# Causal self-attention of a decoder layer: probabilities turned by VectorE in 32x32 blocks, scores and weighing on tiles of TensorE's array

### Which function is being tuned?

```python
qkv = inputs @ W_qkv
q, k, v = jnp.split(qkv, 3, axis=-1)          # heads: (b, l, 16, 64)
score = jnp.einsum('bihd,bjhd->bijh', q, k) / D ** 0.5
mask = jnp.tril(jnp.ones((l, l), dtype=score.dtype))[None, :, :, None]
masked_score = score * mask + 1e+30 * (mask - 1.0)
wmat = jax.nn.softmax(masked_score, axis=2)
out = jnp.einsum('bijh,bjhd->bihd', wmat, v).reshape(b, l, H * D)
```

### What does the change do?

Scores: queries and keys are kept as plain fp32, one head on rows 0 to 63 and the other on rows 64 to 127, and each head's matmul contracts over its 64 rows only. The two heads of a tile are issued in turn, into two PSUM tensors. The mask is added in two parts of 64 rows for each head. ScalarE alone now moves the projections out of PSUM.

Probabilities: GpSimd multiplies them by the reciprocal sums in place; VectorE turns them in 32x32 blocks. After that a row of 32 partitions holds keys of one quarter for 32 queries, so the values are copied by 16 DMAs per pair such that every quarter of partitions holds all four quarters of the values. The weighing then contracts over 32 rows at a time: for each key tile 4 quarters of keys (q) x 4 groups of queries (a, on the row quarters) x 2 heads (on the column halves), into four PSUM banks.

```diff
-        qs = sb("qs", [P, 2, 2, L], F32R)
-        k1 = sb("k1", [P, 2, 2, L], F32R)
-        k2 = sb("k2", [P, 2, 2, L], F32R)
+        qs = sb("qs", [P, 2, L])
+        ks = sb("ks", [P, 2, L])
+        vrep = sb("vrep", [P, 2, 4, LT, P])
+        prob = sb("prob", [P, 2, 1920])
...
+            def spread_values(k, par):
+                sp.wait_ge(v_ready, 2 * k + 2)
+                for q in range(4):
+                    for a in range(4):
+                        sp.dma_start(vrep[32 * a:32 * a + 32, par, q],
+                                     v[32 * q:32 * q + 32]).then_inc(v_in, 16)
...
+            def shares(n, t):                                    # GpSimd
+                for h in range(2):
+                    if h == 0:
+                        pool.wait_ge(inv_ready, 8 * n + t + 1)
+                        pool.sem_inc(passed, 1)
+                    at = prob[:, h, PROB_AT[t]:PROB_AT[t] + (t + 1) * P]
+                    pool.tensor_scalar(at, at, inv[:, t, h:h + 1], None, ALU.mult).then_inc(pn_ready, 1)
...
+            def scores(n, par, t):                               # TensorE
...
+                wait(pe, p_ready, 16 * n + (0 if t < 2 else 2 * t - 2 if t < 4 else 2 * t))
+                width, base = (t + 1) * P, (t % 2) * 512 if t < 4 else 0
                 for c in range((width + 511) // 512):
-                    pe.matmul(S[s % 2][:, cols], q, k2[:, par, h, cols], start=True, stop=False)
-                    mm = pe.matmul(S[s % 2][:, cols], q, k1[:, par, h, cols], start=False, stop=True)
+                    n_cols = min(width - 512 * c, 512)
+                    at = slice(base + 512 * c, base + 512 * c + n_cols)
+                    keys = slice(512 * c, 512 * c + n_cols)
+                    for h in range(2):
+                        rows = slice(h * D, h * D + D)
+                        pe.matmul(S[h][:, at], qs[rows, par, t * P:(t + 1) * P], ks[rows, par, keys],
+                                  start=True, stop=True)
+                for part in range(2):
+                    for h in range(2):
+                        rows = slice(h * D, h * D + D)
+                        mm = pe.matmul(S[h][:, base + t * P:base + (t + 1) * P], identq[rows, part], maskq[rows, part],
+                                       start=False, stop=True, skip_group_check=True)
...
-            def transposes(n, s, fresh=False):
...
-                        mm = pe.transpose(TP[bank][:, (j - j0) * P:(j - j0 + 1) * P],
-                                          prob[:, s % 4, j * P:(j + 1) * P], ident[:, :])
...
+            def weigh(n, par, c, tiles):
+                for k in tiles:
+                    first = max(k - 4 * c, 0)
+                    for q in range(4):
+                        for a in range(4):
+                            rows = slice(32 * a, 32 * a + 32)
+                            for h in range(2):
+                                mm = pe.matmul(O[h * D:(h + 1) * D, a, first * 32:P],
+                                               vrep[rows, par, q, k, h * D:(h + 1) * D],
+                                               turned[c][rows, h, k, q, first:, :].rearrange("p t j -> p (t j)"),
+                                               start=(k == 0 and q == 0), stop=(k == 4 * c + 3 and q == 3))
-                for j in keys:
-                    i0 = max(0, j - 4 * c) * P
-                    for h in range(2):
-                        mm = pe.matmul(OP[h * D:(h + 1) * D, i0:512], v[:, par, j, h * D:(h + 1) * D],
-                                       pt[c][:, h, j, i0:512], start=(j == 0), stop=(j == 4 * c + 3))
...
+            def iteration(n, par, first, last):                  # TensorE
+                project(n, par, K1)
+                project(n, par, Q1)
+                scores(n, par, 2)
+                scores(n, par, 3)
...
+                    weigh(n - 1, 1 - par, 1, range(0, 4))
+                scores(n, par, 4)
+                    weigh(n - 1, 1 - par, 1, range(4, 8))
+                scores(n, par, 5)
...
+                weigh(n, par, 0, range(0, 4))
+                scores(n, par, 6)
...
+                    project(n + 1, 1 - par, K0)
+                    project(n + 1, 1 - par, Q0)
+                scores(n, par, 7)
+                    project(n + 1, 1 - par, V0)
+                    project(n + 1, 1 - par, V1)
+                    scores(n + 1, 1 - par, 0)
+                    scores(n + 1, 1 - par, 1)
...
+            def turn(n, t, h):                                   # VectorE
+                dve.wait_ge(pn_ready, 16 * n + 2 * t + h + 1)
...
+                dve.transpose(turned[t // 4][:, h, 0:t + 1, :, t % 4, :],
+                              prob[:, h, PROB_AT[t]:PROB_AT[t] + (t + 1) * P]
+                              .rearrange("p (k b j) -> p k b j", b=4, j=32)).then_inc(x_ready, 1)
...
+            def iteration(n, par, first, last):                  # VectorE, its second half
...
+                for t in (4, 5, 6, 7):
+                    inverse(n, t - 1)
+                    row_max(n, t, 0)
+                    row_max(n, t, 1)
+                    turn(n, t - 1, 0)
+                    turn(n, t - 1, 1)
```

More of the change, by code:

```diff
@@ L67, in self_attention @@
         wl = sb("wl", [P, 2, KT, 2, P], F32R)
-        qs = sb("qs", [P, 2, 2, L], F32R)
-        k1 = sb("k1", [P, 2, 2, L], F32R)
-        k2 = sb("k2", [P, 2, 2, L], F32R)
[L71 to L79, removed]
+        qs = sb("qs", [P, 2, L])
+        ks = sb("ks", [P, 2, L])
+        v = sb("v", [P, LT, P])
+        vrep = sb("vrep", [P, 2, 4, LT, P])
+        prob = sb("prob", [P, 2, 1920])
+        turned = [sb("turned0", [P, 2, 4, 4, 4, 32]),
+                  x2r[:, :, :].rearrange("p t n -> p (t n)")[:, 0:8192]
+                  .rearrange("p (h k b t j) -> p h k b t j", h=2, k=LT, b=4, t=4)]
+        nmax = sb("nmax", [P, LT, 2])
+        sums = sb("sums", [P, LT, 2])
+        inv = sb("inv", [P, LT, 2])
         ob = sb("ob", [P, 2, 512])
-        ident = sb("ident", [P, P])
-        identb = sb("identb", [P, P], BF16)
-        maskb = sb("maskb", [P, P], BF16)
+        identq = sb("identq", [P, 2, P], BF16)
+        maskq = sb("maskq", [P, 2, P], BF16)
         S = [ctx.enter_context(nc.psum_tensor(f"S{i}", [P, L], F32)) for i in range(2)]
[L85 to L90, removed]
+        O = ctx.enter_context(nc.psum_tensor("O", [P, 4, 512], F32))
+        BANK = (0, 1, 2, 3, 0, 1)
         zero = sb("zero", [P, ROW])
@@ L123, in self_attention, with wait @@
         wv = w_qkv.rearrange("(kt p) (three c) -> p kt three c", p=P, three=3)
+        def wait(eng, signal, count):
+            if not (isinstance(count, int) and count <= 0):
+                eng.wait_ge(signal, count)
         def load_w(eng, par, pair):
@@ L169, in batch @@
                     n = b * PAIRS + n8
+                    if not (last and n8 >= PAIRS - 2):
+                        sp.wait_ge(qk_ready, 4 * n + 4)
+                        load_w(sp, n8 % 2, (n8 + 2) % PAIRS)
                     if not (first and n8 == 0):
                         store(n - 1, 1, 2 * n)
+                    store(n, 0, 2 * n + 1)
                     if not (last and n8 == PAIRS - 1):
[L173 to L182, removed]
+                        spread_values(n + 1, (n8 + 1) % 2)
+                    if n8 == PAIRS - 2 and not last:
+                        for c in range(2):
+                            load_x(b + 1, c)
             batch(0, True, False)
@@ L222, in split_in_two @@
                     ins.then_inc(last, 1)
[L224 to L232, removed]
-                            pool.sem_inc(passed, 1)
[L234 to L240, removed]
@@ new lines, in shares, with batch @@
+            def shares(n, t):
+                for h in range(2):
+                    if h == 0:
+                        pool.wait_ge(inv_ready, 8 * n + t + 1)
+                        pool.sem_inc(passed, 1)
+                    at = prob[:, h, PROB_AT[t]:PROB_AT[t] + (t + 1) * P]
+                    pool.tensor_scalar(at, at, inv[:, t, h:h + 1], None, ALU.mult).then_inc(pn_ready, 1)
+            def batch(b, last):
+                step.start((2 * PAIRS + 2) * b)
+                for n8 in range(PAIRS):
+                    n = b * PAIRS + n8
+                    par = (n8 + 1) % 2
+                    for t in range(LT):
+                        shares(n, t)
+                        if last and n8 == PAIRS - 1:
+                            continue
+                        new_batch = n8 == PAIRS - 1
+                        if t == 1:
+                            pool.wait_ge(w_in[par], 128 * b + 32 * ((n8 + 1) // 2 + 1))
+                            pool.sem_inc(passed, 1)
+                        if t == 1 or t == 2:
+                            split_w(par, 2 - t, None if new_batch else split)
+                        if new_batch and (t == 3 or t == 4):
+                            split_x(b + 1, t - 3, 4 * n + 2 * (t - 3) + 2)
```

(261 more changed lines are left out.)

142 lines of the change are left out of this document (39 added, 103 removed).

### What did one profiled run look like?

One profiled execution on the slowest core, in us unless ns is written; L12 is line 12 of the kernel. 1 busy time (PEld: TensorE's weight loads), 2 busy tenths in 40 slices (PEclk: granted clock), 3 DMA queues, 4 the chain that ended last, 5 costly groups with the idle time before them and its releaser, 6 DMA issues. The chain is left out here.

```text
span 2148.3 us, 34798 instructions
## 1 busy us (share of the span) xinstructions
PE 1968.9 (92%) x11274; PEld 1370.3 (64%) x11275; DVE 1267.8 (59%) x2375; ACT 999.6 (47%) x2063; POOL 388.1 (18%) x585
## 2 busy tenths in 40 slices
PE   6999999999999999999999998999999832999997
PEld 5766766666666666666666665666777621667665
DVE  5666666666666665666665664666667630455553
ACT  4656656655655655665565664243333310112211
POOL 0000010000010000001000000343434334233332
PEclk9999999999999999999999999999999966999999
DMA  7112121211221211211221111121111045401110
GB/s 228 43 38 62 48 56 45 60 41 37 68 61 37 68 41 37 68 46 51 57 53 37 47 51 69 49 81 68 50 49 49 1 185 211 129 28 34 33 32 17
DMA packets 84235, 132.49 MB, mean 62 GB/s; under 512 B 7592, under 2 KB 51959, under 8 KB 83928
## 3 DMA queue, kind: packets, MB, share of 16 engines
q1 hardware_dynamic: 78616, 112.79, 18.0%
q0 software_dynamic: 5280, 13.80, 2.0%
q10 hardware_dynamic: 288, 5.24, 0.6%
HBM read 67.68 MB, written 31.49 MB: 46 GB/s over the span
## 5 line engine op out<-in xcount | busy, mean ns | idle before, releaser
L399 ACT ACTIVATE prob<-S,nmax 128x640 f32<-128x640 f32 (+7 forms) x512 | 378.8, 740 | 271.4 <-DVE nmax L469 267.5
L469 DVE TENSOR_REDUCE nmax<-S 128x1 f32<-128x640 f32 (+7 forms) x512 | 383.6, 754 | 130.0 <-PE S L310 122.9
L322 PE MATMUL TP<-ident,prob 128*128 128x128 f32 x2304 | 343.6, 276 | 0.9 <-ACT x2r L408 0.7
L308 PE MATMUL S<-k,qs 128*128 128x512 f32 (+2 forms) x768 | 307.1, 400 | 34.6 <-ACT prob L399 31.2
L308 PEld LDWEIGHTS S<-k,qs 128*128 128x128 f32 x768 | 144.8, 189 | 184.4 <-ACT prob L399 91.2
L309 PE MATMUL S<-k,qs 128*128 128x512 f32 (+2 forms) x768 | 261.1, 348 | 0.0
L322 PEld LDWEIGHTS TP<-ident,prob 128*128 128x128 f32 x2304 | 247.3, 142 | 7.4 <-ACT prob L399 0.9
L218 POOL CAST wh<-wraw 128x256 fp32r<-128x256 f32 x62 | 26.1, 421 | 1113.8 <-DMA wraw<-in_attn_W_qkv 1113.8
L352 PE MATMUL OP<-x2r,v 128*64 128x512 f32 (+3 forms) x1024 | 220.0, 531 | 0.0
L408 ACT ACTIVATE x2r<-TP 128x512 f32<-128x512 f32 x256 | 152.6, 596 | 144.2 <-PE TP L322 144.2
L454 DVE SCALAR_TENSOR_TENSOR k<-PR,k 64x512 fp32r<-64x512 f32 x126 | 86.8, 689 | 139.2 <-ACT k L393 137.2
(11 more groups left out here) (177 smaller groups left out, 2878.5 us busy)
## 6 DMA issues: line engine op xcount, KB each, us to landing
k<-k SPq DMA_DIRECT2D x128, 256.0 KB, 4.3
attention_t<-ob SPq DMA_DIRECT2D x64, 256.0 KB, 2.0
ot<-attention_t SPq DMA_DIRECT2D x8, 2048.0 KB, 8.3
w<-in_ffn_W SPq DMA_DIRECT2D x16, 1024.0 KB, 9.9
wraw<-in_attn_W_qkv SPq DMA_DIRECT2D x64, 192.0 KB, 4.2
sorted_rows<-zero SPq DMA_DIRECT2D x1, 5148.0 KB, 19.4
x2r<-sorted_rows POOLq DMA_DIRECT2D x39, 132.0 KB, 2.4
xf<-in_xT SPq DMA_DIRECT2D x8, 512.0 KB, 3.8
```

The costliest lines, as they stand in the source:

```text
L308: pe.matmul(S[s % 2][:, cols], q, k2[:, par, h, cols], start=True, stop=False)
L322: mm = pe.transpose(TP[bank][:, (j - j0) * P:(j - j0 + 1) * P], prob[:, s % 4, j * P:(j + 1) * P], ident[:, :])
L399: act.activation(prob[:, s % 4, 0:(t + 1) * P], S[s % 2][:, 0:(t + 1) * P], ACT.Exp, bias=nmax[:, s % 2:s % 2 + 1], accum_out=sums[:, par, ...
L469: dve.tensor_reduce(nmax[:, s % 2:s % 2 + 1], S[s % 2][:, 0:(t + 1) * P], AX.X, ALU.max, negate=True).then_inc(max_ready, 1)
```

### What were the times without the change?

| what | before |
|---|---|
| median of 3 runs | 2149.85 us (2148.31 to 2151.32) |
| time of the profiled execution | 2148.3 us (span 2148.3 us) |
| mean granted TensorE clock | 0.975 |
| PE busy | 1968.9 us, 92% |
| PEld busy | 1370.3 us, 64% |
| DVE busy | 1267.8 us, 59% |
| ACT busy | 999.6 us, 47% |
| POOL busy | 388.1 us, 18% |

### What happened to the run time?

Slower: a run takes 5.0% more time than it did.

| what | before | after |
|---|---|---|
| median | 2149.26 us (4 runs, 2148.31 to 2151.32) | 2259.3 us (4 runs, 2247.53 to 2260.4) |
| profiled execution | 2148.3 us span | 2257.3 us span |
| instructions executed | 34798 | 75670 |
| granted clock, 300 to 1000 us | 1.00 | 0.92 |
| PE busy, 300 to 1000 us | 675.47 us | 548.28 us |

The ratio is 1.0497, 95% interval 1.0472 to 1.0522: slower by 5%, and TensorE is idle for a fifth of the stage.

The account below looks back on a forecast made before the run. TensorE was taken to bound the stage: 31 us of work plus 5 us gives about 36 us a pair instead of 40.7, over 32 pairs 145 us less, 2005 us; predicted 2010 us, range 1910 to 2500.

Parts of the forecast that it names:

- TensorE is nearly always at work: In the attention stage, TensorE hardly idles, so its start-to-start times sum to the pair, 40.7 us before the change.
- The sum: TensorE's work per head pair: projections 10.1 us, scores 9.7, masks about 1, weighing 9.7; together 31 us.
- The columns themselves: Columns streamed by TensorE in projections, scores, masks and weighing, with row halves and narrow tiles overlapping: 31 us a pair.
- The strongest way to slower: In the weighing, 768 loads a pair not overlapping across row quarters: 42 us, kernel about 2870 us; "a large chance".
- The intermediate case: In the weighing, weight loads overlap partly, some 20 us a pair for the loads; kernel near 2200 us.
- 5 us for what shows of the chain: Serial scores, row maxima and exponentials of the four widest tiles, mostly filled by other work; 5 us added, with tiling switches.

### Why was the prediction wrong?

The forecast was 2010 us, faster by 6.5%; measured were 2259.3 us, slower by 5%. The main cause of the outcome is that TensorE ran out of instructions: the weighing on eight tiles needs 768 matmul records (an fp32 matmul is two in the trace) and 768 weight loads for a pair of heads, they are executed faster than they arrive, and TensorE stood idle for 7.5 of the 43.4 us of a pair with nothing to wait for that the profile shows (it marks this as issue). With twice the columns in each matmul and half as many of them, the same columns took 232 us less (2027.2 us); with the same number of matmuls over half the columns the kernel was no faster (2287.6 us). The measured time lies inside the stated range of 1910 to 2500 us, but that range was open upward for slow weight loads, which didn't come.

- **That TensorE is nearly always at work, so that its start-to-start times add up to the pair.** This step failed. The sum counted columns, priced from full-length matmuls (512 columns, 1.08 us for four passes), and had no term for handing over instructions; this term measured 7.5 us. A pair of heads went from some 248 matmul records to 904, its loop of two pairs from some 990 matmul and load instructions to 3616. The trace of the kernel before has no idle time of TensorE's matmuls marked issue from 200 to 1200 us, and 29 instruction packets in the whole run where the changed kernel has 280.
- **The columns themselves, 31 us a pair.** This is right for long matmuls only. With the weighing in a quarter of the records and GpSimd's scaling cut to 32 columns, all of TensorE's columns were still there and a pair took 29.4 us (1797 us for the kernel), 8.5 of them for the weighing that the sum had at 9.7. Row halves and eight tiles do work side by side. In the changed kernel itself TensorE was busy for 34.3 us a pair, and 13.1 of them went to the weighing (17573 records in 300.6 us, from 200 to 1200 us). A short record has a price of its own: 128 of them took 1.66 us with 96 to 32 columns and 2.08 us with 128 columns, 13 to 16 ns each. From these two figures I estimate 11.2 us a pair for the weighing at the full clock (256 + 2 x 64 records of 128 columns, 2 x 192 shorter ones); the rest of the 13.1 us would be the lower clock.
- **The strongest way to slower, 768 weight loads at 55 ns each.** It didn't come: a load on a tile keeps the load side busy for 15.6 ns, and 128 matmul records with their loads pass in 2.08 us. The intermediate case, a partial overlap with 20 us of loads, "near 2200 us", came close in time but named the wrong thing: no load was slow, the instruction was not there yet. Its figure doesn't follow from the prediction's own terms either: with 20 us in place of 9.7 for the weighing they give about 41 us a pair, or 46 with the 5 us for the chain, that is some 2160 or 2310 us.
- **5 us for what shows of the chain of scores, maxima and exponentials, so about 36 us a pair.** In the changed kernel TensorE's waits for other engines came to 1.5 us a pair. Once instructions were at hand a pair did take 36.1 us, but that was luck: it was because of GpSimd, to which the sum gave no time. Its scaling takes 1.73 us on the mean, 27.4 us a pair, one operation behind the other, and VectorE can't turn a tile before it. Without most of it the pair fell to 29.4 us.

That this shows as a supply of instructions rests on four numbers that fit together: stops after 128 or 256 records; packets of 16.4 KB, 256 instructions; 96 packets fewer for 24576 instructions fewer; and no stop at all, with 32 packets in the whole run, once the loop was 1312 matmul and load instructions long. In the weighing of one pair the packets came one at a time, 3.5 to 4.3 us apart, where TensorE used up the 256 instructions of one in 2.08 us; halving the columns of each matmul didn't change that distance much (3.6 to 4.8 us). The Trainium skill has the mechanism in "Runtime: NRT & Kernel Launch", section Instruction fetch mechanics: blocks of 256 instructions are refilled by the sequencer's own DMA queue, TensorE's instruction memory takes 2048, and a taken branch to a target outside the current window of two blocks stalls. The trace agrees with the block and with the stop of 2.7 us where the loops of 2080 and 3616 instructions jump back. It doesn't agree with a window of two blocks: the loop of 1312, more than five blocks, jumped back without a stop, so that more than two are kept, as 2048 would allow. The page also calls the refill hidden behind the rate of issue; here it was not, since 256 instructions were used up in 2.08 us and the five stops of that weighing last 0.4 to 1.9 us.

The clock fell too. TensorE's mean granted clock was 0.92 in the attention, where it was 1.00 before. In one pair it was 1.00 ahead of a 2.76 us stop, 0.50 (1.2 of 2.4 GHz) for 2.7 us behind it and 1.00 again after that; two projection matmuls took 1.05 us at the lower level and 0.61 us at the higher. This doesn't belong to stops for instructions alone: with a quarter of the weighing records there were none, TensorE waited for the blocks that VectorE turns instead, and the clock was again 0.92; it came back to 0.99 when GpSimd's scaling was cut as well. How much of the loss the clock makes by itself wasn't tried.

What stays open is why a packet takes so long to be of use. In the weighing of that one pair each of the five stops ends 2.3 to 2.7 us behind a packet, and packets stand 3.5 us or more apart. Traffic of the copies isn't the reason: with an eighth of the bytes of the 2 MB of value copies a pair the time was 2252.8 us, and in two of the five stops, of 1.85 and 1.81 us, no DMA engine moved anything.

### What carries over to other kernels?

When work is cut into small tiles, count instructions per pass of the loop and not only columns: look at the instruction queue's packets in the profile and at idle time whose releaser is the issue itself, and prefer longer matmuls on a tile to more of them. Here a matmul record with its load cost some 13 ns however short it was, and in a loop too long to be kept each 256 instructions came 3.5 to 4.3 us behind the 256 before, longer than they took to be executed. A bound that is lifted shows the next one only then, so the gain of moving work to a slow engine (27.4 us of scaling a pair on GpSimd) can't be read from the time while something else is late.

### What did the runs show of the hardware?

- Eight 32x64 tiles work at once: 128 fp32 records of 128 columns with 128 loads passed in 2.08 us, 16 ns a record, and 128 records of 96 to 32 columns in 1.66 us, 13 ns a record. One record lasts 282 ns and one load 144 ns on the mean, so that they overlap across tiles.
- A TensorE loop of 1312 matmul and load instructions was not moved again in each round (32 packets in the run), one of 2080 was (184 packets).
- While the long loop was moved, packets of 256 instructions came one at a time, 3.5 to 4.3 us apart in the weighing, also where no DMA engine moved anything else.
- GpSimd took 2.85 us to scale 128x1024 fp32 in place, where ScalarE's exponential over the same shape took 1.12 us and VectorE's turn of it 1.25 us.
